# Zeros up to 128 rows in the contractions over the model width, and one ScalarE function for the first experts' gate

## The chip, the cores and the metric

The kernel runs on one core of one Trainium2 chip. The metric is the device time of one execution in microseconds (us). All operands are fp32; each product of two fp32 tiles shows in the trace as two MATMUL records on TensorE (PE), each with a weight load (PEld) of its own. A single transpose is one record.

## The reference, cut to what matters

`h` has 16 sequences of 250 tokens, model width C = 192. Four sublayers follow a small audio front end; `ln` is a layer norm over the width.

```python
h = tok(x)                                        # frames -> power -> mel -> log -> dct -> 192
# A: 12 heads of 16, each query keeps its 100 largest scores
q, k, v = split(ln(h) @ w_qkv)
attn = softmax(where(q k^T / 4 >= kth_largest(100), q k^T / 4, -inf))
h = h + (attn @ v) @ w_proj + b_proj
# B: 8 experts of width 192, top 2
gu   = minimum(ln(h) @ Wgu + bgu, 7)
gate, up = gu[..., :192], maximum(gu[..., 192:], -7)
act  = (up + 1) * gate * sigmoid(1.702 * gate)
h = h + sum_over_top2(score * (act @ Wd + bd))
# C: linear attention with 64 random relu features per head
q, k, v = split(ln(h) @ w_qkv.T + b_qkv)
h = h + (relu_features(q) @ (relu_features(k)^T v)) / normaliser @ w_proj.T + b_proj
# D: 16 experts (8 of width 128, 8 of width 256), top 8
h = h + sum_over_top8(comb * (gelu(ln(h) @ w1) @ w2))
```

## The kernel before, in words

The work is written out by hand for each engine; there is no scheduler. Each engine runs its own program, and semaphores tie them together. The four stages A, B, C, D run one after the other; inside a stage a loop runs over the 16 sequences ("batches" b; the first two and the last two are unrolled, the middle twelve are six turns of a hardware loop of two batches each). A batch is N = 250 tokens in two halves of P = 125.

**The model width on the partitions.** 192 rows don't fit on 128 partitions, so each contraction over the width is two matmuls into the same PSUM area: tile 0 on 128 rows, tile 1 on 64 (on 65 where a bias row hangs on it). `two_k` (L421 to L426) issues them, and the list `KT = [(0, 128), (1, C - 128)]` (L65) gives their rows. `x_transpose` (helper `transposes`, L428 to L433) turns the normalised tokens `xn` into `xT`, width on partitions; ScalarE copies the two tiles from PSUM (L806, L807).

**Stage A** has 48 units of 4 heads: `a_qk` (L425), the scores `a_scores` (L503, a contraction over the 16 rows of one head), a search for the 100th largest score on ScalarE (L863) and VectorE (L1238 to L1260), the transposes of the probabilities (L523) and the product with v, 17 columns wide (L537).

**Stage B** has 12 slots per batch. In slot s TensorE issues `m_up` (the gate's 128 of 1536 columns and the same of `up`, N = 250: 8 records), then `m_down` of slot s - 2 (N = 192: 4 records, L644). Behind slot 1 comes the next batch's `x_transpose`, behind slot 2 its `route`, behind slot 6 its `comb_transpose`. The router's weights then go to one row by DMA, are spread over the partitions by GpSimd (L396, L397), and copied in another order into `cmid` (L404), which also frees `cmid_set`. VectorE works by `m0_slot(new, was)`: gate = min(g + bias, 7) (L1360); act of the slot before = (tanh + 1) * gc (L1367), after ScalarE's tanh (L955); up (L1371); hid of the slot before (L1377), which `m_down` waits for; gc = gate * router weight (L1385).

**Stage C**, per batch on TensorE: `c_qp` (L710) and `c_kp` (L721) make the features with the block-diagonal projection, `c_proj` and `c_qk` (L425), `c_ctx` (L731, 34 columns each), `c_v` (L425), `c_out` (L743, 34 columns each).

**Stage D** is like B with 8 up records and 8 down records per slot, a gelu on ScalarE (L960) and one VectorE product (L1396).

## Time and profile before

| | us |
|---|---|
| median of 3 runs | 3546.9 (3481.23 to 3558.54) |
| the profiled execution, whole | 3507.51 |
| its span on the core | 3505.7 |
| PE busy | 3238.2 (92%) |
| DVE (VectorE) busy | 2012.3 (57%) |
| ACT (ScalarE) busy | 1497.2 (43%) |
| mean granted TensorE clock | 0.718 of full speed |

Stages in the span: A about 75 to 1525 us, B 1525 to 2289, C 2306 to 2708, D 2763 to the end. A granted clock of 1.00 is 2.4 GHz, 0.50 is 1.2 GHz; a number in between is a mean over a stretch that had both.

### The profile page before, as it was taken

The page shows a single profiled execution, that of the slowest core. Times are in us where ns is not written, and L with a number is a line of the kernel's source. Part 1 is how long each engine was busy: PE and PEld are TensorE (multiplying, and loading weights), DVE is VectorE, ACT ScalarE, POOL GpSimd, SP SyncE. Part 2 cuts the span into 40 slices and gives each one's busy share as a digit, 9 for nine tenths or more (in the row PEclk, how much of TensorE's full clock was granted, in tenths as well). Part 3 has the DMA queues.
Part 4 walks back from the last instruction along what each step waited for, and adds up shares of the span by engine and source line. Part 5 has one row for each costly group of instructions (what it writes and reads, how often), then busy time and mean ns, then how long its engine had stood idle before and what let it go on. Part 6 is the DMA issues. An engine that isn't in the chain of part 4 may idle for free.

```text
span 3505.7 us, 42014 instructions
## 1 busy us (share of the span) xinstructions
PE 3238.2 (92%) x11650; PEld 2182.2 (62%) x11650; DVE 2012.3 (57%) x7288; ACT 1497.2 (43%) x4811; POOL 148.9 (4%) x125
## 2 busy tenths in 40 slices
PE   6798999999998998569999999999999899999999
PEld 3366666666665666445555555557777566666666
DVE  3498888888888889933666565732332222222222
ACT  1788888888887888610111111111111122222221
POOL 0000000000000000000111011100000110101110
PEclk6555555555555555555899898987777799999999
DMA  2000000000000000010000000000000000000000
GB/s 95 1 1 1 1 1 1 1 1 1 1 1 1 1 1 1 1 64 1 1 1 1 1 1 0 1 0 0 0 0 0 1 5 5 3 5 5 5 5 7
DMA packets 6175, 19.30 MB, mean 6 GB/s; under 512 B 1798, under 2 KB 4844, under 8 KB 5228
## 3 DMA queue, kind: packets, MB, share of 16 engines
q1 hardware_dynamic: 3120, 13.85, 1.1%
q10 hardware_dynamic: 2848, 3.46, 0.3%
q14 instruction: 171, 1.40, 0.1%
q8 instruction: 36, 0.59, 0.1%
HBM read 13.85 MB, written 3.07 MB: 5 GB/s over the span
## 4 chain that ended last, share of the span: by engine, by line
PE 67%; DVE 15%; ACT 10%; issue 7%; DMA 1%; DVEq 0%; POOL 0%; ACTq 0%; SPq 0%; POOLq 0%
PE bank L425 34%; PE bank L644 13%; ACT late L863 5%; PE bank L503 4%; PE bank L537 3%; PE bank L743 2%; PE bank L710 2%; PE bank L523 2%; ACT pair L863 2%; PE bank L432 2%; PE bank L731 1%; DVE late L1245 1%; PE bank L721 1%; ACT late L881 1%; DVE late L1238 1%
## 5 line engine op out<-in xcount | busy, mean ns | idle before, releaser
L863 ACT ACTIVATE late<-arena,late 125x250 bf16<-125x250 f32 x1152 | 562.1, 498 | 1.2 <-DVE late L1156 1.2
L1396 DVE TENSOR_TENSOR pair<-pair,arena 128x500 f32<-128x500 f32 x192 | 146.9, 765 | 583.8 <-PE bank L644 570.2
L425 PE MATMUL bank<-xT,late 128*128 128x250 f32 (+1 forms) x1536 | 478.8, 419 | 0.0
L537 PEld LDWEIGHTS bank<-vaug,late 125*125 125x125 f32 x1536 | 335.9, 325 | 191.0 <-ACT late L873 137.3
L537 PE MATMUL bank<-vaug,late 125*125 125x17 f32 x1536 | 353.8, 372 | 82.4 <-ACT late L873 82.1
L503 PE MATMUL bank<-late 16*125 16x251 f32 x768 | 374.8, 656 | 14.9 <-ACT late L823 10.3
L425 PEld LDWEIGHTS bank<-xT,late 128*128 128x128 f32 (+1 forms) x1536 | 239.5, 190 | 191.1 <-issue 190.3
L955 ACT ACTIVATE arena<-arena 128x250 f32<-128x250 f32 x192 | 79.1, 412 | 626.9 <-DVE arena L1360 626.9
L960 ACT ACTIVATE pair<-bank 128x500 f32<-128x500 f32 x192 | 112.7, 587 | 536.4 <-PE bank L425 533.0
L644 PE MATMUL bank<-late,pair 128*125 128x192 f32 x1536 | 304.1, 342 | 0.0
L523 PE MATMUL bank<-w_ident,late 125*125 125x125 f32 x768 | 225.1, 447 | 71.1 <-DVE late L1260 70.6
L644 PEld LDWEIGHTS bank<-late,pair 128*125 128x125 f32 x1536 | 246.9, 189 | 61.8 <-issue 60.2
L425 PE MATMUL bank<-xT,w_b_u 128*128 128x250 f32 (+1 forms) x768 | 284.4, 472 | 0.0
L503 PEld LDWEIGHTS bank<-late 16*125 16x125 f32 x768 | 212.3, 314 | 88.3 <-issue 32.2
L425 PE MATMUL bank<-xT,w_b_g 128*128 128x250 f32 (+1 forms) x768 | 266.6, 449 | 0.0
L1360 DVE TENSOR_SCALAR arena<-bank,w_b_bg 128x250 f32<-128x250 f32 x192 | 91.6, 477 | 295.9 <-PE bank L425 278.7
L523 PEld LDWEIGHTS bank<-w_ident,late 125*125 125x125 f32 x768 | 181.0, 327 | 81.8 <-DVE late L1260 75.4
L863 ACT ACTIVATION_READ_ACCUMULATOR late<-arena,late 125x1 f32 x1152 | 226.6, 197 | 0.0
L425 PE MATMUL bank<-xT,w_a_qk 64*128 64x250 f32 (+1 forms) x384 | 220.4, 702 | 0.7 <-ACT xT L807 0.7
L425 PEld LDWEIGHTS bank<-xT,w_b_u 128*128 128x128 f32 (+1 forms) x768 | 127.0, 207 | 144.2 <-issue 144.2
L644 PE MATMUL bank<-w_b_d,pair 128*125 128x192 f32 x768 | 199.0, 387 | 12.2 <-DVE pair L1377 11.7
L863 ACT ACTIVATE pair<-arena,late 125x250 bf16<-125x250 f32 x384 | 187.6, 491 | 7.7 <-DVE late L1156 7.7
(166 smaller groups left out, 4517.9 us busy)
## 6 DMA issues: line engine op xcount, KB each, us to landing
late<-in_d SPq DMA_DIRECT2D x1, 3072.0 KB, 10.6
out_h<-osb ACTq DMA_DIRECT2D x16, 187.5 KB
late<-in_d SPq DMA_DIRECT2D x1, 2304.0 KB, 15.6
arena<-in_frames SPq DMA_DIRECT2D x1, 1562.5 KB
w_b_g<-in_b_g SPq DMA_DIRECT2D x1, 1536.0 KB
w_b_u<-in_b_u SPq DMA_DIRECT2D x1, 1536.0 KB
w_b_d<-in_b_d SPq DMA_DIRECT2D x1, 1152.0 KB
w_a_qk<-in_a_qk SPq DMA_DIRECT2D x1, 768.0 KB
```

Of the source, the lines that this page charges most:

```text
L425: ins = pe.matmul(dst, lhs(t, rows), rhs(t, rows), start=t == 0, stop=t == 1)
L432: ins = pe.transpose(dst[0:rows, t * N + half * P:t * N + half * P + P], src[:, half, 128 * t:128 * t + rows], ident[0:P, 0:P])
L503: ins = pe.matmul(bank[2 + s % 2][0:P, half * (N + 1):(half + 1) * (N + 1)], qk[r:r + DH, qk_slot(u), 0, half * P:half * P + P], qk[r:r + ...
L523: ins = pe.transpose(bank[4][0:P, kh * N + half * P:kh * N + half * P + P], p_sb[:, s % 2, half, kh * P:kh * P + P], ident[0:P, 0:P])
L537: ins = pe.matmul(bank[5][0:P, at:at + VW], pT[:, s % 2, kh, half * P:half * P + P], vaug[:, p, kh, UH * g + s, :], start=kh == 0, stop=kh ...
L644: ins = pe.matmul(D[0:P, half * C:(half + 1) * C], hid[:, s % 2, i, half * P:half * P + P], wd, start=(m == 1 and s == 0 and i == 0 and ha ...
L710: ins = pe.matmul(feat_bank(p, u)[:, i * N:(i + 1) * N], bd[0:rows, t, :], qT[0:rows, p, 0, tile, :], start=True, stop=True)
L863: ins = sc.activation(mk[:, n_par(u), t, :] if k == 3 else junk[:, t, :], s_sb[:, ub, t, 0:N], ACT.Sign, bias=thr[:, (n_par(u) + k + 1) % ...
L955: sc.activation(tanh[:, s % 2, :], gate[:, s % 2, :], ACT.Tanh, scale=ALPHA / 2).then_inc(tanh_set, 1)
L960: sc.activation(gl[:, s % 2, :, :].rearrange("p i n -> p (i n)"), bank[1 + s % 3][:, 0:2 * N], ACT.Gelu_apprx_tanh).then_inc(gelu_set, 1)
L1360: dv.tensor_scalar(gate[:, s % 2, :], U[:, 0:N], w["b_bg"][:, s:s + 1], LIMIT, ALU.add, ALU.min).then_inc(gate_set, 1)
L1396: dv.tensor_tensor(hid[:, s % 2, :, :], gl[:, s % 2, :, :], c, ALU.mult).then_inc(hid_set[1], 1)
```

## The change

Four things.

1. Every contraction over the model width uses 128 rows in both tiles. `xn` and `o_sb` get a width of CP = 256 (column 192 is 1, the rest 0), so their transposes fill 128 partitions, and the copies to `xT` and `oT` become one copy of 128 x 500. Weight tiles already had zeros there; `c_qk` gets a layout of 256 columns for q and for k (zeroed on GpSimd, loaded by two DMAs), the bias product of stage B gets 128 rows of `combT` and `b_bd` instead of 8. `c_qp` and `c_kp` use 128 rows throughout. The scores keep their 16 rows.
2. In stage B one ScalarE function, `Gelu_apprx_sigmoid`, reads the gate from PSUM with its bias and gives gate * sigmoid(1.702 * gate). The limit of 7 is applied to its result (GATE_MAX). VectorE has 3 operations per slot instead of 5.
3. The halving of the router weights (L1344) and the doubling of `bd` go.
4. `divide` writes `o_sb` in two operations instead of one.

```diff
@@ two_k, m_up, m_down
-            def two_k(dst, lhs, rhs, bias=False):
-                for t, rows in KT:
-                    rows += bias and t == 1
-                    ins = pe.matmul(dst, lhs(t, rows), rhs(t, rows), start=t == 0, stop=t == 1)
+            def two_k(dst, lhs, rhs):
+                for t in (0, 1):
+                    ins = pe.matmul(dst, lhs(t), rhs(t), start=t == 0, stop=t == 1)
...
-                        ins = pe.transpose(dst[0:rows, t * N + half * P:t * N + half * P + P],
-                                           src[:, half, 128 * t:128 * t + rows], ident[0:P, 0:P])
+                        ins = pe.transpose(dst[:, t * N + half * P:t * N + half * P + P],
+                                           src[:, half, 128 * t:128 * t + 128], ident[0:P, 0:P])
...
-                    ge(pe, gate_set, 12 * b + s - 2)
+                    ge(pe, glu_set, 12 * b + s - 2)
...
-                                      combT[0:E0, p, half * P:half * P + P], bd2[:],
+                                      combT[:, p, half * P:half * P + P], b_bd[:],
@@ c_qk, c_qp
-                    for tile, (_, cols) in enumerate(KT):
-                        ins = two_k(bank[1 + i][0:cols, tile * N:(tile + 1) * N],
-                                    lambda t, r: w["c_qk"][0:r, t, at:at + cols],
+                    for tile in (0, 1):
+                        ins = two_k(bank[1 + i][:, tile * N:(tile + 1) * N],
+                                    lambda t: w["c_qk"][:, t, i, 128 * tile:128 * tile + 128],
...
-                        ins = pe.matmul(feat_bank(p, u)[:, i * N:(i + 1) * N], bd[0:rows, t, :],
-                                        qT[0:rows, p, 0, tile, :], start=True, stop=True)
+                        ins = pe.matmul(feat_bank(p, u)[:, i * N:(i + 1) * N], bd[:, t, :],
+                                        qT[:, p, 0, tile, :], start=True, stop=True)
@@ ScalarE
-                sc.copy(xT[:, p, 0, :], bank[0][:, 0:N])
-                sc.copy(xT[0:C - 128, p, 1, :], bank[0][0:C - 128, N:2 * N]).then_inc(xt_set[ph], 1)
+                sc.copy(xT[:, p, :, :].rearrange("q t n -> q (t n)"), bank[0][:, 0:2 * N]).then_inc(xt_set[ph], 1)
...
-                            sc.activation(tanh[:, s % 2, :], gate[:, s % 2, :], ACT.Tanh,
-                                          scale=ALPHA / 2).then_inc(tanh_set, 1)
+                            sc.wait_ge(up_ps[0], 12 * b + s + 1)
+                            ge(sc, gc_set, 12 * b + s - 1)
+                            sc.activation(glu[:, s % 2, :], bank[1 + s % 3][:, 0:N], ACT.Gelu_apprx_sigmoid,
+                                          bias=w["b_bg"][:, s:s + 1]).then_inc(glu_set, 1)
```

In VectorE's program of stage B the operations of a slot stand in another order. Here is the turn from slot 11 of one batch to slot 0 and 1 of the next, on VectorE, before (`arena` holds gate, tanh, up, gc and act; `pair` holds hid):

```order
L1377 SCALAR_TENSOR_TENSOR pair<-arena 128x250 [waits down_ps0,u_set,act_set]
L1385 TENSOR_TENSOR arena<-arena 128x250 [waits gate_set]
L1360 TENSOR_SCALAR arena<-bank,w_b_bg 128x250 [waits gc_set,bup1_set,up_ps0]
L1367 SCALAR_TENSOR_TENSOR arena<-arena 128x250 [waits gc_set,tanh_set]
L1371 TENSOR_SCALAR arena<-bank,bup 128x250 [waits hid_set0]
L1377 SCALAR_TENSOR_TENSOR pair<-arena 128x250 [waits down_ps0,u_set,act_set]
L1385 TENSOR_TENSOR arena<-arena 128x250 [waits cmid_set,gate_set]
L1052 TENSOR_SCALAR xn<-h,mv,rstd 125x192 [waits xt_ps1]
```

The same place in the changed kernel:

```order
L1369 SCALAR_TENSOR_TENSOR pair<-arena 128x250 [waits down_ps0,gc_set,u_set]
L1375 TENSOR_SCALAR arena<-bank,bup 128x250 [waits up_ps0]
L1361 SCALAR_TENSOR_TENSOR arena<-arena 128x250 [waits hid_set0,glu_set,cmid_set]
L1369 SCALAR_TENSOR_TENSOR pair<-arena 128x250 [waits down_ps0,gc_set,u_set]
L1375 TENSOR_SCALAR arena<-bank,bup 128x250 [waits up_ps0,bup1_set]
L1055 TENSOR_SCALAR xn<-h,mv,rstd 125x192 [waits xt_ps1]
```

The wait for `cmid_set` stood in the last operation of slot 0, behind hid of slot 11; it stands in the first one now, ahead of hid of slot 11.

On ScalarE, stage B, the slots 2 to 5 with the router's exp between slot 3 and 4, before (L955 is the tanh, L939 the exp):

```order
L807 COPY xT<-bank 64x250
L955 ACTIVATE arena<-arena 128x250 [waits act_set,gate_set] x2
L939 ACTIVATE el<-dl 125x2x8 [waits dl_set0]
L955 ACTIVATE arena<-arena 128x250 [waits act_set,gate_set] x3
L926 COPY combT<-bank 8x250 [waits down_ps0,row_set0,ct_ps0]
```

And in the changed kernel (L957 is the gate function, L941 the exp):

```order
L810 COPY xT<-bank 128x500 [waits up_ps0,xt_ps1]
L957 ACTIVATE arena<-bank,w_b_bg 128x250 [waits gc_set,up_ps0] x2
L941 ACT_TABLE_LOAD
L941 ACTIVATE el<-dl 125x2x8 [waits dl_set0]
L957 ACT_TABLE_LOAD [waits gc_set]
L957 ACTIVATE arena<-bank,w_b_bg 128x250 [waits up_ps0]
L957 ACTIVATE arena<-bank,w_b_bg 128x250 [waits gc_set,up_ps0] x2
L928 COPY combT<-bank 8x250 [waits down_ps0,row_set0,ct_ps0]
```

Two table loads per batch have come in around the exp.

## Rows read from the trace of the kernel before

**Rows 1.** Page: granted clock in 40 slices, tenths of full speed

```profile
PEclk6555555555555555555899898987777799999999
```

**Rows 2.** Windows, stages A, B, C, D: start:end, length, busy of each engine, PEclk

```profile
75.00:1525.00 1450.00, 1263.64 (x3948) 903.33 (x3947) 1218.41 (x5066) 1157.88 (x4087) 0.00 (x0) 0.50 0.01 3
...
1660.00:2289.00 629.00, 617.23 (x2313) 367.61 (x2312) 403.37 (x1191) 87.12 (x226) 66.79 (x70) 0.92 0.00 1
...
2306.00:2708.00 402.00, 398.47 (x1672) 294.15 (x1672) 124.15 (x309) 50.98 (x154) 0.00 (x0) 0.76 0.00 0
...
2808.00:3505.00 697.00, 693.31 (x3023) 463.58 (x3022) 171.55 (x401) 155.50 (x258) 61.82 (x28) 1.00 0.02 5
```

**Rows 3.** Windows, two stretches inside stage B, same columns

```profile
1562.00:1660.00 98.00, 98.00 (x214) 56.48 (x214) 33.60 (x112) 8.36 (x22) 4.60 (x5) 0.50 0.00 0
...
2170.00:2250.00 80.00, 79.61 (x326) 48.01 (x324) 57.34 (x169) 12.28 (x32) 9.41 (x10) 1.00 0.00 1
```

**Rows 4.** Groups by form, PE, 1575 to 1656 us: rows*columns, mean ns

```profile
L425 PE MATMUL bank<-xT,w_b_u 128*128 128x250 f32 x28 | 16.8, 704 | 0.0
L425 PE MATMUL bank<-xT,w_b_u 64*128 64x250 f32 x27 | 16.4, 705 | 0.0
```

**Rows 5.** Timeline of POOL, stage B: the marker once per batch

```profile
1587.24 0.18 POOL L396 TENSOR_TENSOR carrier<-carrier 1x1 f32<-1x1 f32 x1 [37.32 <-DMA arena<-combT]
...
1661.30 0.19 POOL L396 TENSOR_TENSOR carrier<-carrier 1x1 f32<-1x1 f32 x1 [56.48 <-DMA arena<-combT]
...
1918.37 0.18 POOL L396 TENSOR_TENSOR carrier<-carrier 1x1 f32<-1x1 f32 x1 [22.06 <-DMA arena<-combT]
...
1975.90 0.18 POOL L396 TENSOR_TENSOR carrier<-carrier 1x1 f32<-1x1 f32 x1 [39.80 <-DMA arena<-combT]
...
2196.64 0.18 POOL L396 TENSOR_TENSOR carrier<-carrier 1x1 f32<-1x1 f32 x1 [22.35 <-DMA arena<-combT]
...
2236.65 0.18 POOL L396 TENSOR_TENSOR carrier<-carrier 1x1 f32<-1x1 f32 x1 [22.10 <-DMA arena<-combT]
```

**Rows 6.** Timeline, start of batch 4 (a loop turn), in order of time

```profile
1768.61 2.07 POOL L404 COPY arena<-arena 64x1000 f32<-64x1000 f32 x2
...
1769.84 1.30 PE L425 MATMUL bank<-xT,w_b_u 128*128 128x250 f32 x4
1771.48 0.48 DVE L1360 TENSOR_SCALAR arena<-bank,w_b_bg 128x250 f32<-128x250 f32 x1 [4.68 <-PE bank L425]
...
1773.05 1.64 PE L644 MATMUL bank<-w_b_d,pair 128*125 128x192 f32 x4 [1.91 <-DVE pair L1377]
```

**Rows 7.** Windows at the start of batch 8 (a loop turn), columns of rows 2

```profile
1930.00:1940.00 10.00, 8.47 (x35) 4.93 (x34) 5.70 (x17) 0.94 (x3) 2.17 (x3) 0.99 0.01 2
1940.00:1974.00 34.00, 34.00 (x80) 20.01 (x78) 12.31 (x44) 3.67 (x10) 0.00 (x0) 0.50 0.00 0
```

**Rows 8.** Timeline of PE, part of two batches of stage C

```profile
2351.54 5.28 PE L710 MATMUL bank<-arena,w_c_bd 128*128 128x250 f32 x12
...
2367.13 2.87 PE L731 MATMUL bank<-vaug,arena 125*128 125x34 f32 x24
2369.83 2.78 PE L425 MATMUL bank<-w_c_v,xT 128*125 128x192 f32 x8
2372.41 5.09 PE L743 MATMUL bank<-cbd,arena 128*125 128x34 f32 x24
```

**Rows 9.** Groups by form, PE, stage C: transposes of 128 and of 64 columns

```profile
L432 PE MATMUL bank<-w_ident,o_sb 125*128 125x125 f32 x30 | 7.2, 327 | 0.0
...
L432 PE MATMUL bank<-w_ident,o_sb 125*64 125x125 f32 x30 | 6.4, 299 | 0.0
```

**Rows 10.** Timeline, start of batch 14 (no loop turn)

```profile
2212.39 2.17 POOL L404 COPY arena<-arena 64x1000 f32<-64x1000 f32 x2
...
2215.38 0.92 PE L644 MATMUL bank<-w_b_d,pair 128*125 128x192 f32 x4
```

**Rows 11.** Groups by form, ACT, whole span

```profile
L939 ACT ACT_TABLE_LOAD x17 | 21.8, 1283 | 0.3
```

More of the change, by code:

```diff
@@ L64 @@
 UB = 6
-KT = [(0, 128), (1, C - 128)]
+CP = 256
+GATE_MAX = LIMIT / (1.0 + float(np.exp(-ALPHA * LIMIT)))
 class Chain:
@@ L263, in build @@
         cmid = own([128, 2, E0 // 2, N])
-        gate = own([128, 2, N])
-        tanh = own([128, 2, N])
+        glu = own([128, 2, N])
         up = own([128, 2, N])
         gc = own([128, 2, N])
-        act = own([128, 2, N])
         phase()
@@ L374, in _ @@
                 for name in LOADS[k]:
-                    sp.dma_start(w[name][:], d[name]).then_inc(loaded[k], 16)
+                    if name == "b_bd":
+                        sp.wait_ge(consts_set, 1)
+                        sp.dma_start(b_bd[0:E0, :], d[name]).then_inc(loaded[k], 16)
+                    elif name == "c_qk":
+                        for i in (0, 1):
+                            sp.dma_start(w["c_qk"][:, :, i, 0:C],
+                                         d[name][:, :, i * C:(i + 1) * C]).then_inc(loaded[k], 16)
+                    else:
+                        sp.dma_start(w[name][:], d[name]).then_inc(loaded[k], 16)
         @block.gpsimd
@@ L387, in _ @@
             pool.memset(carrier[0:1, 1:4], 0.0)
+            pool.memset(b_bd[:], 0.0)
+            pool.memset(w["c_qk"][:], 0.0)
+            pool.memset(combT[:], 0.0)
             pool.memset(t8[:], -BIG).then_inc(consts_set, 1)
@@ L718, in c_kp @@
                         u = 3 + 2 * half + tile
-                        rows = KT[tile][1]
                         ge(pe, f_set, 7 * b + u - 1)
                         pe.matmul(feat_bank(p, u)[0:P, 0:n * 128],
-                                  qT[0:rows, p, 1, tile, half * P:half * P + P],
-                                  bd[0:rows, 0:n, :], start=True, stop=True).then_inc(f_ps, 1)
+                                  qT[:, p, 1, tile, half * P:half * P + P],
+                                  bd[:, 0:n, :], start=True, stop=True).then_inc(f_ps, 1)
             def c_ctx(b, p):
@@ L983, in c_qk @@
                 for i in (0, 1):
-                    for tile, (_, rows) in enumerate(KT):
-                        sc.activation(qT[0:rows, p, i, tile, :],
-                                      bank[1 + i][0:rows, tile * N:(tile + 1) * N], ACT.Identity,
-                                      bias=bhalf[0:rows, 2 * i + tile:2 * i + tile + 1],
+                    for tile in (0, 1):
+                        sc.activation(qT[:, p, i, tile, :],
+                                      bank[1 + i][:, tile * N:(tile + 1) * N], ACT.Identity,
+                                      bias=bhalf[:, 2 * i + tile:2 * i + tile + 1],
                                       scale=float(DH) ** -0.25).then_inc(cq_set, 1)
@@ L1354, in m0_slot @@
                     n = 12 * b + s
-                    U = bank[1 + s % 3]
-                    dv.wait_ge(up_ps[0], n + 1)
                     if s == 0:
-                        dv.wait_ge(bup1_set, 1)
-                    ge(dv, gc_set, n - 1)
-                    dv.tensor_scalar(gate[:, s % 2, :], U[:, 0:N], w["b_bg"][:, s:s + 1], LIMIT,
-                                     ALU.add, ALU.min).then_inc(gate_set, 1)
+                        dv.wait_ge(cmid_set, b + 1)
+                    dv.wait_ge(glu_set, n + 1)
+                    ge(dv, hid_set[0], n - 1)
+                    c = cbcs[0][:, p, s, :] if s < E0 else cmid[:, p, s - E0, :]
+                    dv.scalar_tensor_tensor(gc[:, s % 2, :], glu[:, s % 2, :], GATE_MAX, c,
+                                            ALU.min, ALU.mult).then_inc(gc_set, 1)
                 if was:
```

100 lines of the change are left out of this document (42 added, 58 removed).

## The prediction, written before the changed kernel ran

> **What bounds the kernel now.** I read the clock first, because one number spoils every per-instruction average: TensorE is granted 1.2 GHz (0.50) in all of stage A, then 2.4 GHz (1.00) with breaks [rows 1]. By stage [rows 2]: A has 0.50 over 1450 us, B 0.92 from 1660 us on, C 0.76, D 1.00. PE's busy time is 98% of the window in B, 99% in C and in D, and 87% in A, where VectorE has 84% and ScalarE 80%. So B, C and D last as long as TensorE's stream of instructions, and A is a ring of three engines.
>
> Does a busy PE get the high clock? No: 98 us at the start of B, once GpSimd has delivered the first router weights, have PE busy for 98.00 of them and 0.50; another 80 us with the same program have 79.61 and 1.00 [rows 3]. The first takes 98.00/214 = 0.458 us per record, the second 79.61/326 = 0.244 us: the low clock costs a factor of 1.88. That is the largest lever in the profile.
>
> What differs between the stages is how full the array's rows are. Of 16 records in a slot of D four use 64 rows and twelve use 128, and D holds 1.00. Of 12 in a slot of B four use 64, and B goes up and down. A's largest PE group, the scores, uses 16 rows, and A has 0.50. That order is why I take the rows as what counts. What PE did before the clock fell: in batch 8 of B it idled (8.47 busy of 10), then had 0.50 for 34 us although it was busy for all 34 [rows 7]; such a lull stands where the hardware loop turns (batch 4: VectorE took up the gate 1.6 us after `m_up` had ended, and PE waited 1.91 us for hid [rows 6]). In C the fall follows `c_ctx` and `c_out`, 34 columns each, with PE busy throughout [rows 8].
>
> **Part 1, rows.** What padding costs in issue time: nothing for the streaming, since a record on 64 rows takes 705 ns and one on 128 rows 704 ns [rows 4]. A stationary tile that grows from 64 to 128 columns costs 327 - 299 = 28 ns a record [rows 9]: 2 for `x_transpose`, in A and C 2 more for `o_transpose`, in C 8 more for `c_qk`. That is 0.06 us a batch in B and D, 0.34 in C: 16 x 0.34 = 5 us in C, 1 each in B and D. In A 4 x 28 ns = 0.1 us a batch lies beside ScalarE's and VectorE's work.
>
> What it gives in B. The marker on GpSimd comes once per batch, so its steps are batch lengths [rows 5]: 74.1 us (1587.24 to 1661.30, low), 57.5 (1918.37 to 1975.90, with the 34 us at 0.50), 40.0 (2196.64 to 2236.65, all high). From 1587.24 to 2236.65 there are 14 steps in 649.4 us; at 40.0 each they would be 560, so 89 us more than the high clock needs. Before the first marker 25 us of stream, from 1562, at 0.50 would shrink by 1 - 1/1.88 = 47%: 12 us. Sum 101. I take back: part of the loop turn's lull stays (five turns, 1.3 us each, since VectorE then has two operations instead of four ahead of hid): 6; the wait for `cmid` (part 2): 3; wider transposes: 1; short stretches at 0.50 behind each lull, an estimate of half a microsecond per batch: 8. So **B: -83 us**. With the cover gone (the clock falls at each loop turn as in rows 7) five batches cost 57.5 - 40.0 = 17.5 each, and B gains 101 - 88 = 13 less the small costs: about 0.
>
> In C the two groups of 34 columns stay as they are, so I expect the fall to stay and the return to come sooner: `c_v` and `c_qp` (both now on 128 rows throughout) at the low clock last 2.78 and 5.28 us [rows 8]. By the factor 1.88 they'd be 1.48 and 2.81. I count all of `c_v` (1.3) and most of `c_qp` (2.2 of 2.5): 3.5 us for 402/26.5 = 15.2 batches = 53, less 5 for the wider tiles: **C: -48 us**. Ends: nothing (+5), or all of it, `c_out` too (5.09 to 2.71, 2.4 x 15.2 = 36 more) and the last of `c_qp` (4): -88.
>
> In D the clock is 1.00 already: **0 us**. In A the score, transpose and 17-column groups stay as they are, and they are most of PE's time; I expect 0.50 throughout: **A: -2 us** for one copy instead of two on ScalarE and a few moments at 1.00.
>
> **Part 2, the gate function.** VectorE drops from five operations of about 0.45 us to three per slot; PE doesn't wait for it in a slot, so by itself that is worth nothing. Two things are added. First, the wait for `cmid` now stands ahead of hid of the slot before. What queues behind it on VectorE: hid of slot 11, up of slot 0, the normalisation; who waits: PE's `m_down` of slot 11. In batch 14 the copy ended at 2212.39 + 2.17 = 2214.56, and that `m_down` began at 2215.38 [rows 10]. After: 2214.56 + gc 0.41 + hid 0.41 + 0.1 = 2215.5, so 0.1 to 0.2 us late: 16 x 0.2 = 3 us. The ends are 0 and 0.7 us a batch (11 us), if GpSimd ends later against the slot. Second, ScalarE has to switch tables around the router's exp, two loads of 1.283 us [rows 11]. With `m_up` of slot 3 ending at T, the gate function is done at T + 0.5, the first load lies beside VectorE's gc, hid, up and router steps (dl at about T + 2.7), then exp and the second load to T + 4.2, and the gate function of slot 4 to T + 4.6; hid of slot 3 follows at T + 5.5. PE asks for it after `m_up` of slot 5, at T + 2 x 3.12 = T + 6.2. So 0.7 us are left over and the cost is 0. If that cover is gone, the next row says what it costs.
>
> The extra memsets on GpSimd and the second `c_qk` DMA end long before anybody asks for them. The second operation in `divide` adds some 0.15 us per batch, beside PE's work: 0.
>
> **The sum.** -83 - 48 - 2 = -133 us against the profiled execution: 3507.5 - 133 = 3374.5, so **3375 us**. The median before is 3546.9, 39 above the profiled execution; since B's luck with the clock is my candidate for that spread (77 us from lowest to highest), I don't add it, and the change leaves less to luck.
>
> **The rivals.**
>
> *The clock doesn't look at rows.* Then B and C alternate as before. Costs: 5 + 1 + 1 + 3 = 10; the loop turn gives 3 back: about 3515. For it: nothing in the profile proves rows against, say, N. Against it: the order of the stages, and rows 3. The Trainium skill (TensorE: Matmul & The Clock Gate, Part 1) has the gate set by how busy PE has been; by that rule nothing would move here. This trace speaks against the plain reading, with 98.00 us busy of 98 at 0.50. Chance 0.10.
>
> *Only half of it.* B holds the clock but falls at the loop turns, or C stays as it is: -48 - 35 or -83 + 5, so 3425 to 3430. For it: rows 7 show how easily one lull of 1.9 us costs 34. Chance 0.13.
>
> *A wait in the slot that wasn't there (the slower end).* If the table switches or the `cmid` wait make hid late by about 2 us beyond my count, PE idles once in each batch of B as in rows 6, and the clock falls each time as in rows 7. Each batch then costs 57.5 us instead of the present mean of 649.4/14 = 46.4: 16 x 11 = +178, less C's 48: about 3637. It decides where hid of slot 3 comes more than 0.7 us later than T + 5.5, or the `cmid` copy some 2 us later. Against it: D switches tables in the same place and keeps 1.00. Chance 0.04.
>
> *A rises too.* If 128 rows in `a_qk`, `a_v` and `a_proj` are enough in A, PE's 1264 us there shrink, and VectorE (1218 of 1450) becomes the bound: at most 1450 - 1218 = 232 us less, more likely half: 3260. Against it: 768 score records on 16 rows are untouched. Chance 0.05.
>
> **How the numbers follow.** The forecast has the rest, 0.68, with its own range 3335 to 3415 (C's ends -88 and -20, B's -95 and -65). Below it only the rise in A, above it the half case and the no-clock case. To hold 8 in 10 I take the half case in and leave out most of the others: **3325 to 3440**. A difference of 2% is about what this measurement can tell; the border is 3546.9 x 0.98 = 3476. Faster: forecast, half case and A's rise, 0.86. Same: the no-clock case, 0.10. Slower: 0.04.
>
> **What will show it.** Granted clock of B 0.97 or more, with batch steps of 40 to 42 us from batch 1 on; no 34 us stretch at 0.50. C at 0.85 or more, 23 us a batch. D's steps as before. A at 0.50 and 1450 us long within 15. `m_down` waiting for hid less than 1.5 us a batch. I'm wrong if C or B show the old pattern of the clock with full rows, or if PE waits for hid inside the batch.

## The result: 3070 us, a ratio of 0.875, below the predicted range

| | before | after |
|---|---|---|
| median of ten runs each | 3537.33 (3481.23 to 3602.09) | 3069.97 (3062.55 to 3078.73) |
| the profiled execution, whole | 3507.51 | 3067.9 |
| its span | 3505.7 | 3066.1 |
| mean granted clock | 0.718 | 0.778 |

The ratio is 0.8753, with a 95% interval of 0.8719 to 0.8788. It compares the fast runs alone, since some executions of the kernel before fell into a slower state, so it isn't the quotient of the two medians. The forecast was 3375 us and its range began at 3325. The direction was right and the size wrong by a factor of more than three: 440 us of span against the 133 of the sum.

The page of the changed kernel: busy times and the granted clock in 40 slices.

```profile
PE 2596.0 (85%) x11650; PEld 2189.6 (71%) x11650; DVE 1859.6 (61%) x6920; ACT 1541.2 (50%) x4746; POOL 150.2 (5%) x128
...
PEclk9655555555555555555699999999999899999999
```

The stages again as windows (start:end, length, busy of PE, PEld, DVE, ACT, POOL, PEclk); these answer to [rows 2].

```profile
75.00:1482.00 1407.00, 1112.49 (x3948) 876.61 (x3948) 1222.17 (x5094) 1153.69 (x4055) 0.00 (x0) 0.57 0.01 3
1520.00:2118.00 598.00, 507.48 (x2474) 451.75 (x2474) 287.67 (x891) 140.87 (x259) 71.35 (x75) 0.94 0.00 0
2118.00:2422.00 304.00, 291.59 (x1745) 250.19 (x1743) 132.30 (x352) 54.23 (x132) 0.00 (x0) 0.99 0.00 0
2463.00:3066.00 603.00, 591.19 (x3234) 552.25 (x3233) 175.81 (x428) 166.33 (x263) 65.99 (x30) 1.00 0.02 6
```

Counting each stage on TensorE from its first record, its transposes included, to the next stage's first record gives a table without gaps (us, clock in brackets; D ends with the span):

| | A | B | C | D |
|---|---|---|---|---|
| before | 1444.5 (0.50) | 775.3 (0.85) | 427.6 (0.75) | 781.8 (0.97) |
| after | 1398.3 (0.56) | 653.9 (0.92) | 303.6 (0.97) | 630.0 (0.98) |
| difference | -46 | -121 | -124 | -152 |
| forecast | -2 | -83 | -48 | 0 |

The largest part is in D, where the clock was 1.00 before and is 1.00 now, and where the forecast had nothing. GpSimd's marker comes once per batch; here are two neighbouring ones of D in either kernel, before first: steps of 47.11 and 38.36 us (over ten steps 47.2 and 38.3).

```profile
3019.99 0.18 POOL L396 TENSOR_TENSOR carrier<-carrier 1x1 f32<-1x1 f32 x1 [35.84 <-issue]
...
3067.10 0.18 POOL L396 TENSOR_TENSOR carrier<-carrier 1x1 f32<-1x1 f32 x1 [36.77 <-issue]
```

```profile
2712.62 0.18 POOL L407 TENSOR_TENSOR carrier<-carrier 1x1 f32<-1x1 f32 x1 [27.97 <-DVE pair L1387]
...
2750.98 0.18 POOL L407 TENSOR_TENSOR carrier<-carrier 1x1 f32<-1x1 f32 x1 [28.15 <-DVE pair L1387]
```

So TensorE does the same slots in less time at the same clock. The weight loads say where. First the groups of loads (PEld) by form in D of the kernel before; the last part of a row is the idle time ahead of such loads and what ended it.

```profile
L644 PEld LDWEIGHTS bank<-late,pair 128*125 128x125 f32 x1424 | 226.7, 188 | 56.6 <-issue 55.3 <-DVE pair L1396 1.3
L425 PEld LDWEIGHTS bank<-xT,late 128*128 128x128 f32 x704 | 112.6, 189 | 57.2 <-issue 56.6
L425 PEld LDWEIGHTS bank<-xT,late 64*128 64x128 f32 x704 | 103.6, 184 | 113.3 <-issue 113.3
```

And after:

```profile
L435 PEld LDWEIGHTS bank<-xT,late 128*128 128x128 f32 x1488 | 275.2, 190 | 24.4
L652 PEld LDWEIGHTS bank<-late,pair 128*125 128x125 f32 x1501 | 252.4, 187 | 9.1 <-DVE pair L1387 0.2
```

A load lasts about as long on 64 rows as on 128 (184 and 189 ns). What went is the idle time ahead of the loads: 227 us in the three groups before, 33.5 in the two after. In the timeline of PEld before it is there each time the row count changes, 0.32 us with nothing to wait for:

```profile
3199.91 0.30 PEld L425 LDWEIGHTS bank<-xT,late 128*128 128x128 f32 x2 [0.32 <-issue]
3200.53 0.29 PEld L425 LDWEIGHTS bank<-xT,late 64*128 64x128 f32 x2 [0.32 <-issue]
3201.14 1.27 PEld L644 LDWEIGHTS bank<-late,pair 128*125 128x125 f32 x8 [0.32 <-issue]
```

After, eight loads follow one another without it:

```profile
2702.42 1.57 PEld L435 LDWEIGHTS bank<-xT,late 128*128 128x128 f32 x8
```

The reading is that a load may run under the matmul ahead of it when both use 128 rows, and has to stand behind that matmul when one uses 128 rows and the other 64. Where such pairs of records alternate, a 250-column record takes 0.31 us from start to start, on average, instead of 0.211 at the high clock, and 0.57 instead of 0.418 at the low one.

It isn't the row count as such. Where a bias row hangs on tile 1 it has 65 rows, and between 128 and 65 rows the kernel before shows no cost. In its stage A both `a_v` (64 rows in tile 1, first line) and `a_proj` (65 rows, second line) have 192 columns and the low clock. Mean durations are 600 and 523 ns; from start to start a record takes 0.47 us on average in the first and 0.320 in the second, which is the 0.320 that both have with 128 rows throughout.

```profile
L425 PE MATMUL bank<-w_a_v,xT 64*125 64x192 f32 x56 | 28.0, 600 | 0.0
L425 PE MATMUL bank<-w_a_p,oT 65*125 65x192 f32 x56 | 23.6, 523 | 0.0
```

In stage C, at the high clock, the eight records of `c_proj` take 1.47 us with 65 rows in tile 1 (from 2361.20 us, before) and 1.47 us with 128 (from 2182.00 us, after). So "a change of the row count" means below a change between 128 and 64 rows. Whether 65 rows instead of 128 would have been enough for `m_up`, and what they would do to the clock, no run shows. One slot of B shows the sum of it, four changes at the high clock: 2200.08 to 2203.20 = 3.12 us before, 1656.01 to 1658.35 = 2.34 us after.

```profile
2200.08 1.20 PE L425 MATMUL bank<-xT,w_b_g 128*128 128x250 f32 x4
2201.21 1.30 PE L425 MATMUL bank<-xT,w_b_u 128*128 128x250 f32 x4
2202.45 0.92 PE L644 MATMUL bank<-w_b_d,pair 128*125 128x192 f32 x4
```

```profile
1656.01 1.01 PE L435 MATMUL bank<-xT,w_b_g 128*128 128x250 f32 x4
1656.86 1.01 PE L435 MATMUL bank<-xT,w_b_u 128*128 128x250 f32 x4
1657.70 0.81 PE L652 MATMUL bank<-w_b_d,pair 128*125 128x192 f32 x4
1658.35 1.01 PE L435 MATMUL bank<-xT,w_b_g 128*128 128x250 f32 x4
```

B gained more than forecast although it got a wait that the forecast had priced at 0.1 to 0.2 us a batch. The start of batch 4 in the changed kernel, in order of time: `cmid` is copied at the end of GpSimd's chain, then come gc of slot 0, hid of slot 11, and the `m_down` that PE waited 4.87 us for. This answers to [rows 6].

```profile
1661.98 2.06 POOL L415 COPY arena<-arena 64x1000 f32<-64x1000 f32 x2
1664.27 0.42 DVE L1361 SCALAR_TENSOR_TENSOR arena<-arena 128x250 f32<-128x250 f32 x1 [7.63 <-POOL arena L415]
1664.61 0.41 DVE L1369 SCALAR_TENSOR_TENSOR pair<-arena 128x250 f32<-128x250 f32 x1
...
1665.08 1.32 PE L652 MATMUL bank<-w_b_d,pair 128*125 128x192 f32 x3 [4.87 <-DVE pair L1369]
```

### The profile page after: what moved, and what is told of

The parts are those of the page before. It is cut to its first block, busy times and chain, and to the rows that moved or that the text cites. A ratio compares the mean times of both kernels' runs of the same rounds, so it can differ in the third digit from the quotient of the medians.

```text
span 3066.1 us, 41387 instructions
## 1 busy us (share of the span) xinstructions
PE 2596.0 (85%) x11650; PEld 2189.6 (71%) x11650; DVE 1859.6 (61%) x6920; ACT 1541.2 (50%) x4746; POOL 150.2 (5%) x128
## 3 DMA queue, kind: packets, MB, share of 16 engines
q1 hardware_dynamic: 3520, 13.85, 1.3%
## 4 chain that ended last, share of the span: by engine, by line
PE 40%; DVE 24%; issue 17%; ACT 11%; POOL 4%; DMA 2%; DVEq 1%; ACTq 0%; POOLq 0%; SPq 0%
PE bank L435 17%; PE bank L652 8%; ACT late L865 6%; POOL arena L408 3%; PE bank L512 3%; PE bank L546 3%; DVE late L1247 2%; DVE late L1101 2%; DVE late L1172 2%; DVE late L1240 2%; DVE late L1250 2%; DVE late L1244 2%; DVE late L1262 2%; ACT pair L865 2%; PE bank L715 1%
## 5 line engine op out<-in xcount | busy, mean ns | idle before, releaser
L546 PE MATMUL bank<-vaug,late 125*125 125x17 f32 x1536 | 328.1, 354 | 123.7 <-ACT late L875 121.9
L435 PE MATMUL bank<-xT,late 128*128 128x250 f32 x1536 | 360.2, 377 | 0.0
L435 PEld LDWEIGHTS bank<-xT,late 128*128 128x128 f32 x1536 | 286.3, 191 | 26.0
L1361 DVE SCALAR_TENSOR_TENSOR arena<-arena 128x250 f32<-128x250 f32 x192 | 83.1, 433 | 339.7 <-ACT arena L957 195.8
L957 ACT ACTIVATE arena<-bank,w_b_bg 128x250 f32<-128x250 f32 x192 | 90.2, 470 | 359.7 <-PE bank L435 357.6
L652 PE MATMUL bank<-w_b_d,pair 128*125 128x192 f32 x768 | 170.5, 347 | 91.2 <-DVE pair L1369 91.2
L652 PEld LDWEIGHTS bank<-w_b_d,pair 128*125 128x125 f32 x768 | 136.5, 196 | 115.5 <-DVE pair L1369 109.3
L435 PE MATMUL bank<-xT,w_b_g 128*128 128x250 f32 x768 | 208.4, 396 | 0.0
L435 PE MATMUL bank<-xT,w_b_u 128*128 128x250 f32 x768 | 201.5, 386 | 0.0
L883 ACT ACTIVATE late<-arena,late 125x250 f32<-125x250 f32 x384 | 173.4, 506 | 10.6 <-issue 10.6
```

Source lines behind the costliest of these rows:

```text
L435: ins = pe.matmul(dst, lhs(t), rhs(t), start=t == 0, stop=t == 1)
L546: ins = pe.matmul(bank[5][0:P, at:at + VW], pT[:, s % 2, kh, half * P:half * P + P], vaug[:, p, kh, UH * g + s, :], start=kh == 0, stop=kh ...
L652: ins = pe.matmul(D[0:P, half * C:(half + 1) * C], hid[:, s % 2, i, half * P:half * P + P], wd, start=(m == 1 and s == 0 and i == 0 and ha ...
L883: ins = sc.activation(e_sb[:, s, half, :], s_sb[:, ub, t, 0:N], ACT.Exp, bias=nmx[:, ub, t:t + 1], scale=float(DH) ** -0.5)
L957: sc.activation(glu[:, s % 2, :], bank[1 + s % 3][:, 0:N], ACT.Gelu_apprx_sigmoid, bias=w["b_bg"][:, s:s + 1]).then_inc(glu_set, 1)
L1361: dv.scalar_tensor_tensor(gc[:, s % 2, :], glu[:, s % 2, :], GATE_MAX, c, ALU.min, ALU.mult).then_inc(gc_set, 1)
```

## The experiments

Two theories stood at the start. *Changes*: each change of the row count between successive records costs a fixed time, whatever the clock. *Clock*: full rows only raise the clock. The other questions were what the gate function is worth, and what bounds A and B now. The kernel before ran beside each of the four groups, with medians of 3551 (e1 to e4), 3541 (e5 to e8), 3528 (e9 to e11) and 3520 us (e12, one run), so absolute times of different groups agree within some 1%.

**e1: the kernel before, with `m_up` in another order.** All of tile 0 is done for gate and up, then all of tile 1. Four changes of the row count per slot become two; the rows themselves stay as they were, in B and in D.

```diff
-                for i, wt in enumerate(tiles):
-                    ins = two_k(bank[1 + s % 3][:, i * N:(i + 1) * N],
-                                lambda t, r: wt[0:r, t, :], lambda t, r: xT[0:r, p, t, :])
+                for t, r in KT:
+                    for i, wt in enumerate(tiles):
+                        ins = pe.matmul(bank[1 + s % 3][:, i * N:(i + 1) * N], wt[0:r, t, :],
+                                        xT[0:r, p, t, :], start=t == 0 and i == 0, stop=t == 1,
```

> The kernel before, with one thing changed: m_up in stages B and D issues tile 0 of both outputs and then tile 1 of both, so that the row count changes twice per slot (128 to 64 to 128) and not four times. Rows, columns and records are the same. Theory 1 (a weight load isn't pulled ahead of the running matmul where the row count changes; each change costs PE about 0.2 us at the high clock): stage D, at 1.00 before and after, goes from 47.2 to 42.4 us a batch, B gains as much or more, sum about 3350 us. Theory 2 (all of the gain was the clock): D stays at 47 us a batch and the sum is above 3450.

Measured: 3380.59 us (3365.07 to 3389.67), ratio 0.9548 [0.9470, 0.9625]. D's stage is 704.4 us instead of 781.8, and its step 42.4 (mean of ten). Marker, window and loads of D:

```profile
3018.74 0.18 POOL L396 TENSOR_TENSOR carrier<-carrier 1x1 f32<-1x1 f32 x1 [30.92 <-issue]
...
3061.48 0.18 POOL L396 TENSOR_TENSOR carrier<-carrier 1x1 f32<-1x1 f32 x1 [32.42 <-issue]
```

```profile
2750.00:3300.00 550.00, 550.00 (x2672) 433.31 (x2670) 177.40 (x364) 140.09 (x233) 57.81 (x26) 1.00 0.02 5
```

```profile
3025.70 0.77 PEld L625 LDWEIGHTS bank<-xT,late 128*128 128x128 f32 x4
3026.79 0.72 PEld L625 LDWEIGHTS bank<-xT,late 64*128 64x128 f32 x4 [0.32 <-issue]
3027.83 1.27 PEld L646 LDWEIGHTS bank<-late,pair 128*125 128x125 f32 x8 [0.32 <-issue]
```

The clock is 1.00 as before, and half the changes give about half the gain: (47.2 - 42.4)/24 = 0.20 us for each of the 24 changes removed per batch, and (47.2 - 38.3)/48 = 0.19 us for all 48. The 0.32 us gap stands at each of the two changes and nowhere among the eight loads between them. This decides for *changes* in D without a single zero row.

**e2: the changed kernel, `m_up` of D back on 64 rows in tile 1.**

```diff
-                    ins = two_k(bank[1 + s % 3][:, i * N:(i + 1) * N],
-                                lambda t: wt[:, t, :], lambda t: xT[:, p, t, :])
+                    for t in (0, 1):
+                        r = C - 128 if m == 1 and t == 1 else 128
+                        ins = pe.matmul(bank[1 + s % 3][:, i * N:(i + 1) * N], wt[0:r, t, :],
+                                        xT[0:r, p, t, :], start=t == 0, stop=t == 1)
```

> The changed kernel with tile 1 of m_up on 64 rows again in stage D alone; nothing else differs and the result is the same. Theory 1: D's batch goes from 38.3 back to about 47 us (four changes of row count per slot at 0.19 us, 12 slots: +9) at a granted clock of 1.00, sum about 3066 + 140 = 3206 us. Theory 2: D keeps 38 us a batch as long as its clock is 1.00, sum about 3070.

Measured: 3231.51 us, one run. D's stage is 783.7 us, as before the change, its step 46.76, the clock 1.00; A, B and C stay as in the changed kernel.

```profile
2888.06 0.18 POOL L407 TENSOR_TENSOR carrier<-carrier 1x1 f32<-1x1 f32 x1 [36.31 <-issue]
...
2934.82 0.18 POOL L407 TENSOR_TENSOR carrier<-carrier 1x1 f32<-1x1 f32 x1 [36.44 <-issue]
```

All of D's 152 us hang on the row count of this one group.

**e3: full rows, old gate path.** The halving that the old path needs stands in its last operation.

```diff
+                    c = cbcs[0][:, p, s, :] if s < E0 else cmid[:, p, s - E0, :]
+                    dv.scalar_tensor_tensor(gc[:, s % 2, :], gate[:, s % 2, :], 0.5, c, ALU.mult, ALU.mult).then_inc(gc_set, 1)
```

> The changed kernel with the old gate path (tanh on ScalarE, five operations on VectorE; the factor 0.5 sits in the product with the router weight, so the halving and doubling stay out). If the rows are the whole gain: 3040 to 3110 us. VectorE then has 28 us of work in a batch of B, near PE's 30, and the wait for cmid stands late in the slot again, so B comes to 36 to 40 us a batch. If the gate function carries a good part of the gain (VectorE was the limit in B): above 3150.

**e4: the kernel before, with the new gate path alone.**

```diff
+                            sc.activation(glu[:, s % 2, :], bank[1 + s % 3][:, 0:N], ACT.Gelu_apprx_sigmoid,
+                                          bias=w["b_bg"][:, s:s + 1]).then_inc(glu_set, 1)
...
+                    dv.scalar_tensor_tensor(gc[:, s % 2, :], glu[:, s % 2, :], GATE_MAX, c,
+                                            ALU.min, ALU.mult).then_inc(gc_set, 1)
```

> The kernel before with the new gate path alone; 64 and 65 rows as before. By my account it is worth nothing: PE doesn't wait for VectorE in a slot of 3.1 us, so 3500 to 3560 us, ratio 0.99 to 1.01. If VectorE held B: B shorter by 20 us or more, ratio below 0.99. If the wait for cmid ahead of hid hurts already at a 40 us batch and brings the clock down at each batch start: ratio above 1.01.

Measured: e3 3042.70 us (3039.95 to 3050.83), ratio 0.8595 [0.8532, 0.8657]; e4 3515.05 us (3474.86 to 3561.24), ratio 0.9880 [0.9824, 0.9936]. So the rows are all of the gain, and more: with them the old gate path is 27 us faster than the new one (the intervals of the two ratios, e3's and the changed kernel's, lie apart), without them the new path gains 1.2%, some 40 us, less than the 2% that count as a difference here. In e3 B's stage is 630.5 us instead of 653.9, which is most of the 27. Waits of PE in B (us in total, times, longest) for the changed kernel and for e3:

```profile
PE bank L652 <- DVE pair L1369: 85.5, 44, 5.2
```

```profile
PE bank L445 <- DVE xn L1058: 51.0, 14, 4.0
PE bank L655 <- DVE pair L1381: 21.9, 16, 2.4
```

The old path waits too, for the normalised tokens (`xn`) behind the same `cmid` copy, and a little for hid, 12.6 us less in all.

**e5: the changed kernel with all of B's `m_up` and `m_down` on 64 rows.** Half of each contraction is left out; there is no change of row count inside or between slots.

```diff
+                    for t in (0, 1):
+                        r = 64 if m == 0 else 128
+                        ins = pe.matmul(bank[1 + s % 3][:, i * N:(i + 1) * N], wt[0:r, t, :],
+                                        xT[0:r, p, t, :], start=t == 0, stop=t == 1)
...
+                                        hid[0:64 if m == 0 else 128, s % 2, i, half * P:half * P + P],
```

> The changed kernel with every m_up and m_down record of stage B on 64 rows: both tiles of m_up use rows 0 to 63 of their 128, m_down uses the first 64 rows of hid and weights. So a part of the contraction is left out in stage B; the count of records, their columns and their spacing stay, and the row count changes only around transposes and routing. If how full the rows are sets the clock: B is granted 0.50, a slot takes 8 x 0.418 + 4 x 0.32 = 4.6 us, a batch 57 us, the sum is about 3066 + 280 = 3345 us. If a dense stream of records is enough: B keeps 0.92 and 39 us a batch, the sum stays near 3070.

Measured: 3417.14 us, one run; B 1007.7 us instead of 653.9, 61 us a batch. A window inside B:

```profile
1700.00:1900.00 200.00, 200.00 (x529) 164.68 (x528) 66.21 (x201) 32.71 (x58) 14.52 (x15) 0.50 0.00 0
```

PE is busy for 200.00 of 200 us and has 0.50. The spacing of records, 0.418 us for 250 columns, is that of full rows at the low clock, so 64 rows as such cost nothing; the clock costs all of it, and here it follows how full the rows are. This PE never idled in the window, and the changed kernel's, busy for 507.48 of 598 us, had 0.94. It is one stage with all of its large groups on 64 rows: with a quarter of the records on 64 rows D kept 1.00 [rows 2], and with a third of them B had stretches at either level [rows 3]. The Trainium skill (TensorE: Matmul & The Clock Gate, Part 1) makes the clock follow how busy PE has been; the measurement decides here.

**e6: the changed kernel, A's scores over all 128 rows.** It computes the sum of four heads' scores in place of each head's own.

```diff
-                                    qk[32 * s:32 * s + DH, qk_slot(u), 0, half * P:half * P + P],
-                                    qk[32 * s:32 * s + DH, qk_slot(u), 1, :], start=True, stop=True)
+                                    qk[:, qk_slot(u), 0, half * P:half * P + P],
+                                    qk[:, qk_slot(u), 1, :], start=True, stop=True)
```

> The changed kernel with the score matmuls of stage A over all 128 rows, without masking: each head's scores are then the sum of four heads' scores, so stage A computes something else; times of its search may move a little with the data. If full rows bring the high clock in A as well: clock of A 0.57 to above 0.85, and A, now 1398 us, comes down towards VectorE's 1222 us, by 40 to 150 us. If A's clock is held down by its short records (17 columns, transposes) instead: 0.55 to 0.65, and only the changes of row count at the scores go, worth some 20 us of PE time that A mostly hides.

Measured: 3056.89 us, one run; A 1386.5 us instead of 1398.3.

```profile
75.00:1482.00 1407.00, 965.20 (x3966) 822.18 (x3966) 1221.60 (x5097) 1154.83 (x4059) 0.18 (x1) 0.65 0.01 5
```

The clock went from 0.57 to 0.65 and PE's busy time from 1112 to 965 us, and the stage kept 12 of those 147 us. A has room on PE now. That VectorE (busy 1222 of 1407) and ScalarE (1155) with their hand-overs hold it is read from these shares; no run made either of them faster.

**e7: the changed kernel, hid of slot 11 and up of slot 0 ahead of the product that waits for `cmid`.**

```diff
+                if new and not turn:
+                    gated()
...
+                if turn:
+                    gated()
```

> The changed kernel; in slot 0 of each batch of B, VectorE does hid of slot 11 and up of slot 0 ahead of the product that waits for cmid, as the kernel before did. PE now idles 4.9 us a batch there. Theory (the order of that wait costs time): PE's m_down of slot 11 no longer waits, the next one (slot 0) waits about 2.7 us, so 2.2 us a batch or 35 us in all come back: about 3035 us. If the time is set by when the router weights arrive and not by the order: PE idles as long in another place, 3060 to 3075.

Measured: 3063.86 us (3061.74 to 3064.27), ratio 0.8648 [0.8612, 0.8683]; B 643.6 us. The 35 us of the first theory didn't come, 6 us did (10 by B's stage in the trace), inside the range of the second. PE's waits in the same window:

```profile
PE bank L442 <- DVE xn L1055: 62.6, 14, 6.5
PE bank L652 <- DVE pair L1376: 19.0, 29, 0.9
```

The wait went to the next thing behind `cmid` on VectorE, the `xn` for `x_transpose`. So what ends late is the router's chain, and where its wait stands matters little.

**e8: e7 with the router's chain started early.** In B the next batch's normalisation comes ahead of slot 0, `x_transpose` stands in slot 0 instead of 1, `route` in 1 instead of 2, `comb_transpose` in 3 instead of 6, ScalarE's and VectorE's parts with them.

```diff
-                            if s == 1:
+                            if s == m:
...
-                            if s == 2:
+                            if s == (1, 2)[m]:
...
-                            if s == 6:
+                            if s == (3, 6)[m]:
...
+                    if m == 0 and not last:
+                        normalise(ph, b + 1, 1 - p)
```

> As the run before, and in stage B the next batch's normalisation, transpose, routing and comb_transpose stand one to three slots earlier (comb_transpose behind slot 3 and not 6), so that the router weights arrive about 7 us earlier. If B is held by their arrival: no wait for cmid, B at 1.00 nearly throughout, 31 to 33 us a batch for 39.5, about 2950 us. If something else holds B (VectorE, table loads around exp): 35 us or more a batch, above 3000.

Measured: 2949.75 us (2946.07 to 2953.60), ratio 0.8324 [0.8290, 0.8359]. B is 531.2 us instead of 653.9, its step 31.4 us. This version beats both kernels. Window and waits of PE:

```profile
1530.00:2000.00 470.00, 461.07 (x2426) 417.74 (x2426) 292.42 (x870) 137.03 (x251) 69.74 (x73) 1.00 0.00 1
```

```profile
PE bank L652 <- DVE pair L1376: 8.5, 15, 0.8
```

So the router's chain was the bound of B in the changed kernel. It runs from the normalisation to `cmid`, with 18 us of it on GpSimd; the run moved all of it and doesn't single out a part.

**e9: the changed kernel, `a_qk` of A on 64 rows in tile 1.**

```diff
+                    r = rows if t == 1 else 128
+                    ins = pe.matmul(dst, lhs(t)[0:r], rhs(t)[0:r], start=t == 0, stop=t == 1)
...
-                                lambda t: xT[:, p, t, :])
+                                lambda t: xT[:, p, t, :], C - 128)
```

> The changed kernel with tile 1 of a_qk in stage A on 64 rows again (four changes of row count per unit of four heads, 48 units); the result is the same. Stage A went from 1444 to 1398 us with the change, where I had forecast 2. If the changes of row count at a_qk are the cause: 4 x 0.32 us a unit at the low clock is 61 us of PE time, of which A, a ring of three engines, shows 20 to 45: A at 1420 to 1445 us. If the few moments at 1.00 are the cause and stay: A stays within 10 us of 1398.

Measured: 3081.21 us, one run; A 1414.6 us, 16 of the 46 us back. That lies between the two ranges that I had given, and clear of the 1397 to 1403 us of A in the runs that leave it as changed.

**e10: the changed kernel, C's contractions over the width on 64 rows in tile 1** (65 where a bias row hangs on it).

```diff
-                token_major(bank[0], b, p, w["c_v"], C).then_inc(cv_ps, 1)
+                token_major(bank[0], b, p, w["c_v"], C, C - 127).then_inc(cv_ps, 1)
...
+                        r = C - 128 if tile else 128
+                        ins = pe.matmul(feat_bank(p, u)[:, i * N:(i + 1) * N], bd[0:r, t, :],
+                                        qT[0:r, p, 0, tile, :], start=True, stop=True)
```

> The changed kernel with stage C's contractions on 64 (65 with the bias) rows in tile 1 again: c_qk, c_v, c_proj, c_qp, c_kp; the transposes stay on 128, the result is the same. C went from 428 to 304 us. Counting by the kernel's order there are about 20 changes of row count in a batch: at 0.2 us and the high clock 4 us a batch, 64 us in all. If that is all and the clock stays at 0.97: C at 370 us. If the clock also falls, as before the change: C at 420 to 430 us and a clock of 0.73 to 0.78.

Measured: 3209.34 us, one run; C 443.0 us instead of 303.6. Its window:

```profile
2142.00:2560.00 418.00, 414.68 (x1677) 311.31 (x1675) 125.09 (x324) 50.23 (x126) 0.00 (x0) 0.74 0.00 0
```

The changes and the low clock come back together, and no more is needed to get all of C's time back (427.6 before; the 15 us above it I can't account for). The changed kernel's C, with the same 34-column groups, had 0.99.

**e11: e8 with the old gate path.**

```diff
-                    dv.scalar_tensor_tensor(gc[:, s % 2, :], glu[:, s % 2, :], GATE_MAX, c,
-                                            ALU.min, ALU.mult).then_inc(gc_set, 1)
...
+                    dv.scalar_tensor_tensor(act[:, sw % 2, :], tanh[:, sw % 2, :], 1.0, gc[:, sw % 2, :],
+                                            ALU.add, ALU.mult).then_inc(act_set, 1)
```

> Early routing in stage B as in the run before that reached 2950 us, but with the old gate path (tanh, five VectorE operations). If the gate function is worth nothing even where PE is no longer kept waiting: the same 2950 us within 10. VectorE has 28.5 us of work in a batch and a slot of PE is 2.34 us against five operations of 0.45, so I expect it to hold B at some slots: 32 to 35 us a batch for 31.3, 2960 to 3010 us.

Measured: 2971.74 us (2970.28 to 2974.56), ratio 0.8432 [0.8409, 0.8455]; B 555.5 us, step 33.0.

```profile
1530.00:2000.00 470.00, 445.55 (x2311) 395.69 (x2310) 410.45 (x1181) 86.11 (x214) 69.08 (x73) 1.00 0.00 1
```

```profile
PE bank L655 <- DVE pair L1381: 24.2, 29, 1.2
```

With the router early the sign turns round: the new gate path is 22 us faster, since VectorE is busy for 410.45 of 470 us with five operations a slot and for 292.42 with three (the intervals of e8's and e11's ratios lie apart), and PE waits 24.2 us for it instead of 8.5.

**e12: the changed kernel, `a_qk`, `a_v` and `a_proj` of A on 64 or 65 rows in tile 1.** It is e9's edit with these two beside it:

```diff
-                token_major(bank[0], b, p, w["a_v"], C).then_inc(v_ps, 1)
+                token_major(bank[0], b, p, w["a_v"], C, C - 128).then_inc(v_ps, 1)
...
-                                lambda t: wp[:, t, :])
+                                lambda t: wp[:, t, :], C - 127 if k == 0 else 128)
```

> The changed kernel with all of stage A's contractions over the width on 64 (65) rows in tile 1 again: a_qk as in the run before, and a_v and a_proj, 8 more changes of row count per batch; transposes and copies stay as changed. a_qk alone gave back 16 of A's 46 us. If the row counts are all of it: A at 1440 to 1445 us, clock 0.50. If the wider copies on ScalarE (one of 500 columns for two) carry the rest: A stays at 1415 to 1425.

Measured: 3120.83 us, one run; A 1443.5 us. The row counts are all of A's 46 us. `a_v` is what e12 adds in spacing (0.47 us a record); `a_proj` on 65 rows stays at 0.320. How much of the 46 us is the changes and how much the clock (0.50 before, 0.57 after) stays open. The granted clock that this trace records for A, 0.78, doesn't fit the spacing of its records, which is that of the kernel before, and can't be used; the same goes for e1, whose trace records 0.81 for an A that its edit leaves alone.

## Why the prediction was wrong, step by step

**The step that failed is the first sentence of part 1: "What padding costs in issue time: nothing for the streaming, since a record on 64 rows takes 705 ns and one on 128 rows 704 ns".** The two numbers of [rows 4] are right and answer another question. Records on PE overlap, and their mean duration holds the time that a record stands behind the one ahead. Each product is two records, so the stream goes 128, 128, 64, 64, and either form has a change ahead of every second record. So both show the same, longer mean duration (704 and 705 ns, where the 64-row records of e5, without changes, last 620 to 630 ns at the same clock). The comparison that counts is start to start, against a stream without changes: 0.57 against 0.418 us at the low clock of [rows 4]. From this step came "D: 0 us" and the whole reading that B and C could gain by the clock alone. The profile before held the warning: idle time ahead of the weight loads of D, 113.3 us at the 64-row group and 113.8 at the two others, nearly all put down to "issue". I had read the waits and passed over it. e1 and e2 show it both ways, taken away without zeros and put back with them.

The Trainium skill (TensorE: Matmul & The Clock Gate, Part 3) says that a weight load overlaps a running matmul "only when row_grp differs". In these traces a load overlaps where successive records use the same 128 rows (the eight loads after, no gap) and doesn't where 128 and 64 rows alternate (0.32 us at each change); the measurement decides here.

**The clock as the lever in B: right in kind.** e5 shows the mechanism alone: 64 rows throughout, no idling, 0.50. The batches of B went to 0.94, and no stretch of 34 us at 0.50 is left. The forecast of 0.97 or more missed, with a lull of 4.9 us in each batch, but these lulls cost less clock than I had taken from [rows 7]. Windows behind the wait at 1660 to 1665 us: 3 us at 0.50, and 1.00 again.

```profile
1660.00:1665.00 5.00, 0.21 (x1) 0.00 (x0) 0.73 (x3) 0.47 (x1) 2.16 (x3) 1.00 0.00 0
1665.00:1668.00 3.00, 2.92 (x10) 2.75 (x11) 2.03 (x7) 0.41 (x1) 0.00 (x0) 0.50 0.00 0
1668.00:1672.00 4.00, 4.00 (x25) 3.77 (x25) 1.14 (x3) 0.64 (x2) 0.00 (x0) 0.95 0.00 0
```

**B's size: -121 for -83, as the sum of two errors.** My all-high batch of 40.0 us contained the changes: at the same clock and without the wait it is 31.4 (e8). Against it stands the wait. **"16 x 0.2 = 3 us" for `cmid` failed with its base**: I held the copy's end against slots of 3.12 us. The chain takes 18 us from the marker to the end of the copy (1646.25 to 1664.04 after; 2196.64 to 2214.56 before, [rows 5, 10]) and doesn't shrink. What shrank is PE's work that covers it, from `comb_transpose` to the `m_down` of slot 11: 21.8 us before (2193.62 to 2215.38 [rows 10]) and 17.0 after (1643.23 to 1660.21, where PE began to wait).

```profile
2193.62 0.38 PE L610 MATMUL bank<-w_ident,comb 125*8 125x125 f32 x2
```

```profile
1643.23 0.38 PE L618 MATMUL bank<-w_ident,comb 125*8 125x125 f32 x2
```

That is 4.8 us less cover; with the 0.1 to 0.2 us of my count it gives the 4.9 us measured. I had written the point down ("if GpSimd ends later against the slot") with an end of 0.7. With the wait a batch takes 39.3 us on average, so the forecast of 40 to 42 us was nearly met by luck.

**C: -124 for -48.** I expected the fall behind the 34-column groups to stay. It went: C has 0.99, and `c_v`, which took 2.78 us for 8 records [rows 8], takes 1.54. e10 brings both the clock and the changes back. No run tells the two parts of the 124 us apart. By the factor of 1.88 [rows 3] a stage of 427.6 us at 0.75 would be about 427.6 x (0.5 + 0.5/1.88) = 327 at 1.00, an estimate of 100 us for the clock, with the changes as the rest. From the other side, C has 14 changes between 128 and 64 rows in a batch (and 8 between 128 and 65), and 16 x 14 x 0.2 us = 45 us, an estimate that leaves some 80 for the clock. Either way the clock is the larger part.

**A: -2 for -46.** The step "they are most of PE's time; I expect 0.50 throughout" was nearly right on the clock (0.57) and wrong on the time, for the reason of part 1: e9 and e12 put it back. The rival "A rises too" had A faster by way of the clock; its 3260 us was nearer than the forecast, but by luck, since most of what came lies in D, B and C.

**The gate function: "by itself that is worth nothing", missed on both sides.** It is worth at most 1.2% on the old rows (e4), costs 27 us on the new ones (e3 against the changed kernel) and gives 22 with the router early (e8 against e11). Of the 27, about 6 are the place of the wait (e7). Another 0.6 us a batch, 10 us in all, stands in the trace behind the second table load. The gate function of slot 4 comes 1.8 us after its `m_up` has ended, and PE waits 0.63 us for hid of slot 3:

```profile
1637.54 1.28 ACT L957 ACT_TABLE_LOAD   x1
...
1640.14 0.92 PE L652 MATMUL bank<-w_b_d,pair 128*125 128x192 f32 x4 [0.63 <-DVE pair L1369]
```

So `comb_transpose` comes 11.13 us after `route`, and 10.53 us in e3. This is the prediction's "0.7 us are left over", and it failed with the same base: hid came at T + 5.4 us, as counted, but PE asked for it at T + 4.8 and not T + 6.2, as the slots are 2.34 us long. The last 10 us or so stay open; no run took the loads away. In e8, too, PE waits for hid about once a batch, for 0.8 us at most.

**The spread.** "The change leaves less to luck" held: ten runs within 16 us, where the kernel before has 121.

The rivals were all about the clock or about a wait. "The clock doesn't look at rows" fell with e5; "only half of it" fell with C at 0.99 and B at 0.94. "A wait in the slot that wasn't there", which I had given 0.04, came with its wait: the `cmid` copy is 4.8 us later against the slots, PE idles 4.87 us once in each batch, and waits for hid some 6 us a batch in all (85.5 us in 14), where I had said less than 1.5. Its price didn't come: the clock was back after 3 us at 0.50 and not after 34. The list of what the result could be had no entry for "same clock, shorter slots", and that is 152 us of D and a part of each other stage.

## What to carry to other kernels

Compare matmul forms by the time from start to start in a stream, not by mean record durations, and read the idle time ahead of weight loads marked as issue: it is a cost even where PE is "busy" for the whole window. In fp32 streams avoid the alternation of 128 and 64 rows, by zero rows or by issuing all tiles of one row count together, and fill 128 rows where the clock is low. When a stream gets a quarter faster, count again every fixed chain that was hidden behind it: the router's chain cost 120 us after the change (e8), and the gate function gives 22.

## What the runs showed of the hardware that I had not expected

- A change of the row count between successive fp32 records (128 to 64 or back) costs about 0.2 us at the high clock: 0.20 from e1, 0.19 from D's step. Mean spacing of 250-column records where 128 and 64 alternate in pairs: 0.31 us at the high and 0.57 at the low clock, against 0.211 and 0.418 where they don't. Records of 192 columns without a change: 0.163 and 0.320.
- A change between 128 and 65 rows costs nothing: 0.320 us a record in `a_proj` at the low clock, with 65 rows in tile 1 as with 128.
- A stream of matmuls on 64 rows with PE busy for 200.00 of 200 us keeps 0.50 (e5), and the same program on 128 rows had 0.94, with PE idle for 15% of the time.
- With full rows the clock came back after 3 us behind a lull of 4.87 us; with a third of the records on 64 rows it stayed at 0.50 for 34 us behind a lull of 1.5 us [rows 7].
